# Padding the patch arrays to 112 rows and reordering the start and the routing of a fused embedding, attention and expert kernel

## The chip, the cores and the metric

The kernel runs on one core of one Trainium2 chip. The metric is the device time of one execution in microseconds. A core has TensorE (matrix products, whose clock is granted at 1.2 or 2.4 GHz), VectorE, ScalarE and GpSimd, and SyncE, which here only issues transfers. All transfers run on the core's 16 DMA engines.

## The reference

For 16 samples, each a picture of 3 x 96 x 96 values and a text of 128 tokens:

```python
x5 = concat([x, right, left, down, up], channels)      # the picture and four shifts by one pixel
t_img = (layernorm(patchify(x5, 16)) * gamma + beta) @ W + b   # 36 patches, 3840 -> 192
t_txt = embedding(tokens) * sqrt(192) + positions              # 128 tokens
h = concat([t_img, t_txt])                                     # 164 rows of 192 per sample
h = h + gated_linear_attention(h)                              # 12 heads, causal by running sums
x2 = norm(h)
e1, e2, w1, w2 = top2(softmax(x2 @ gate_w + gate_b))           # 8 experts, 768 wide
h = h + w1 * expert[e1](x2) + w2 * expert[e2](x2)              # gelu experts
h = h + spec * green_diag(clip(x2 @ v_w + v_b, -3, 3))         # a tridiagonal recurrence over the rows
```

Everything is float32.

## The kernel before, in words

The work goes through four stages. Each engine has one program written out by hand; the engines meet only through semaphores, and every engine takes its instructions in order.

**Start (to about 96 us).** SyncE's queue loads `patch_gb`, then the patch weights in five chunks (lines 310 to 313), then the picture windows `xwin` in two halves of the pictures (lines 314 to 316), all as arrays of `KP` = 108 rows: 2 column parities x 3 channels x 18 window rows. A row has 9 slices (`NK`). One weight chunk is 108 x 9 x 192 floats, one half of the windows 108 x 9 x 512 floats. ScalarE's queue loads tokens, constants and the small weights. VectorE turns tokens into one-hot operands (L1141 to L1145), then folds gain into weights, `weff` (L1150, then four chunks of nine operations, L1156), takes text rows out of PSUM (L1163), and folds squares of the windows (L1175): ScalarE squares a slice of 1024 columns (L451) into one of two buffers, VectorE adds it to `xss`. TensorE makes the sums over beta (L748), text rows (L756), gain sums (L767), and the patch product, eight groups of nine slices (L784). Before group 6 it needs the folded squares for 16 one-column passes (L780; a float32 product is two passes). Behind `square_sums` GpSimd clears rows (L380) and VectorE computes the image statistics (L1179 to L1212). Then come the weights of attention (L1228 to L1237), and GpSimd clears spare rows of `qk` with two memsets (L391, L393), which lie over the patch weights. VectorE norms the first rows (L1250, L1251), TensorE transposes and multiplies them (L825, L836), ScalarE applies a Tanh (L518).

**Attention (to about 300 us).** Not touched.

**Routing (about 308 to 357 us).** VectorE takes the logits and finds each row's two best experts. Then it selects the clipped values `v` for the recurrence (L1466 to L1473), makes the choices a 0/1 operand (L1482, L1486), TensorE counts ranks with two products (L1057, L1059), and VectorE turns them into places in the expert lists (L1498 to L1529). To invert the places, VectorE makes `where` (which tile, L1533), `carry` (row code and weight by tile, L1536, L1537) for all 48 slots, then `pick` (which row of the tile, L1542) in four quarters. TensorE multiplies pick by carry, 48 products of two passes (L1081), waiting for all of carry and then for each quarter of pick. Ahead of that stand the value products (L1068, L1070) and 24 filling products of no use but to keep its clock (`keep_clock`, L741). VectorE turns the result into the rows to read and to write (L1553 to L1559), and GpSimd gathers the first tiles (L415).

**Experts (to the end).** 48 tiles of 128 rows: transpose (L1092), two layers (L1100, L1104, L1126), gelu on ScalarE (L702), a scatter by GpSimd (L428). ScalarE copies the weights of the next expert (L690), by the expert numbers `eid` (L1550).

Of the kernel before, what the change touches and what calls it, by code (L numbers as in the profile page):

```python
# [10 lines left out]
D = 192  # L11
# [11 lines left out]
KP = 2 * CH * WIN  # L23
# [63 lines left out]
def early_fusion_block(nc, a, out):  # L87
# [10 lines left out]
    with ctx:  # L98
# [24 lines left out]
        xsq = p0[0:KP, 0:2 * PT].rearrange("p (u n) -> p u n", u=2)  # L123
# [247 lines left out]
        def _(pool):  # L371
# [5 lines left out]
            pool.wait_ge(s["squares_folded"], NK - 1)  # L377
# [12 lines left out]
            pool.wait_ge(s["weff_ready"], 1)  # L390
            P.memset(qk[64:128, 1, :], 0.0).then_inc(s["spare_cleared"], 1)  # L391
            pool.wait_ge(s["spare_cleared"], 1)
            P.memset(qk[64:128, 3, :], 0.0).then_inc(s["spare_cleared"], 1)  # L393
            pool.wait_ge(s["spare_cleared"], 2)
# [38 lines left out]
        def _(act):  # L433
# [14 lines left out]
            for k in range(NK):  # L448
                if k >= 3:
                    act.wait_ge(s["squares_folded"], k - 2)  # L450
                nc.scalar.activation(xsq[:, k % 2, :] if k else xss, xwin[:, k, :], ACT.Square,  # L451
                                     scale=C("root", KP)[:, k:k + 1]).then_inc(s["squares_ready"], 1)
# [13 lines left out]
            nc.scalar.activation(ln[:, 3, :], ln[:, 2, :], ACT.Sqrt, bias=eps_t[:, :]).then_inc(s["sd_ready"], 1)  # L466

# [268 lines left out]
        def _(pe):  # L736
# [36 lines left out]
            for g in range(PAIRS):  # L773
                if g % 4 == 0:
                    pe.wait_ge(s[f"windows_in{g // 4}"], 16)
                if g == PAIRS - 2:
                    pe.wait_ge(s["text_taken"], PAIRS)
                    pe.wait_ge(s["squares_folded"], NK - 1)
# [283 lines left out]

            pe.wait_ge(s["v_ready"], 1)
# [10 lines left out]

            keep_clock(bank[3], 24)
            per = 2 * SLOTS // CUTS
            pe.wait_ge(s["carry_ready"], 1)
            for n in range(2 * SLOTS):
                if n % per == 0:
                    pe.wait_ge(s["pick_ready"], n // per + 1)  # L1080
                last = nc.tensor.matmul(bank[6][:, 0:2 * TILES], pick[:, n, :], carry[:, n].rearrange("p c t -> p (c t)"),  # L1081
                                        start=n == 0, stop=n == 2 * SLOTS - 1)
            last.then_inc(s["lists_psum"], 1)
# [51 lines left out]
        def _(dve):  # L1135
            ch = Chain(dve, s["dve_chain"])
            V = nc.vector
            dve.wait_ge(s["constants_in"], 16)
            dve.wait_ge(s["tokens_in"], 16)

            ch.done(V.tensor_scalar(tokneg, tok_i, 0, 64.0, ALU.is_lt, ALU.mult))  # L1141
            ch.sync()
            ch.done(V.tensor_tensor(tok_f, tokneg, tok_i, ALU.add))
            ch.sync()
            V.tensor_scalar(tok_f, tok_f, 69.0, C("tok", 70), ALU.min, ALU.is_equal).then_inc(s["onehot_ready"], 1)  # L1145

            dve.wait_ge(s["patch_gb_in"], 16)
            V.tensor_copy(weff[:, :, D], C("mult", KP))
# [22 lines left out]
            for k in range(1, NK):  # L1171
                dve.wait_ge(s["squares_ready"], k + 1)
                if k >= 2:
                    dve.wait_ge(s["squares_folded"], k - 1)
                V.tensor_tensor(xss, xss, xsq[:, k % 2, :], ALU.add).then_inc(s["squares_folded"], 1)  # L1175
# [281 lines left out]
            ch.done(V.memset(vsel[:, :, :], 0.0))  # L1457
            ch.sync()
# [7 lines left out]
            ch.done(V.tensor_scalar(vtok[:, :], lg[:, :, NE], -3.0, 3.0, ALU.max, ALU.min))  # L1466
            ch.sync()
            vt = vtok[:, :].rearrange("p (i k) -> p i k", k=3)
            for half in range(2):
                at = B * half  # L1470
                V.tensor_copy(vsel[:, 2 * half, at:at + B].rearrange("p (i b) -> p i b", b=2), vt[:, :, 0:2])
                for b in range(2):
                    last = V.tensor_copy(vsel[64 * b:64 * b + 64, 2 * half + 1, at:at + B].rearrange("p (i b) -> p i b", b=2)[:, :, b],  # L1473
                                         vt[64 * b:64 * b + 64, :, 2])
            last.then_inc(s["v_ready"], 1)
# [3 lines left out]
            V.tensor_copy(beforeb[:, :], C("before"))  # L1479
            ch.done(V.memset(onesb[:, :], 1.0))  # L1480
# [50 lines left out]
            for w in range(2):  # L1531
                dve.wait_ge(s[f"x2_stored{w}"], 8 * PAIRS)
            ch.done(V.tensor_tensor(where[:, :, :], lohi_f[:, 1, :].unsqueeze(2).to_broadcast([128, 2 * SLOTS, TILES]),  # L1533
                                    C("steps").unsqueeze(1).to_broadcast([128, 2 * SLOTS, TILES]), ALU.is_equal))
            ch.sync()
            V.tensor_tensor(carry[:, :, 0, :], where[:, :, :], C("code").unsqueeze(2).to_broadcast([128, 2 * SLOTS, TILES]), ALU.mult)  # L1536
            V.tensor_tensor(carry[:, :, 1, :], where[:, :, :],  # L1537
                            wk[:, :, :].rearrange("p k s -> p (k s)").unsqueeze(2).to_broadcast([128, 2 * SLOTS, TILES]),
                            ALU.mult).then_inc(s["carry_ready"], 1)
            per = 2 * SLOTS // CUTS  # L1540
# [329 lines left out]
```

## Time and profile before

| what | us |
|---|---|
| median of 3 runs (602.55 to 608.26) | 606.32 |
| the profiled execution, its own time | 606.06 |
| its span | 604.0 |
| windows landed (last half) | 48.57 |
| patch product done | 75.20 |
| VectorE: text statistics, L1179 and L1182, 63.05 to 68.5 | 5.4 |
| VectorE before L1237: waits for TensorE's L809 | 1.25 |
| first expert tile's transpose starts | 356.78 |
| first layer of the second tile starts | 363.04 |
| one expert tile in the loop (TensorE) | 4.57 |
| last expert product ends | 564.1 |

The span runs from the first to the last instruction; the time has about 2 us more. The chain that ended last lies 65% on TensorE, 12% on VectorE and 12% in transfers. Times are from the start of the span; line numbers are those of the kernel before. A timeline row has the start and the time in us, the engine, the line and the operation, and in brackets the idle time before it and what ended it.

### The profile page before, as it was taken

To read this page: it belongs to the slowest core of one execution; us is meant where nothing else is said; L and a number is where in the kernel's file an instruction comes from. 1 tells how busy PE (TensorE), PEld (TensorE's weight loads), DVE (VectorE), ACT (ScalarE), POOL (GpSimd) and SP (SyncE) were. 2 spreads that over 40 slices of the span, in tenths; PEclk is the share of its full clock that TensorE was granted. 3 is DMA by queue.
4 is the path that set the end of the run, shared out by engine and by line. 5 is a ranking of instruction groups with operands and counts; after the bars stand their busy time and mean duration, and the time that the engine had idled before them with its cause. 6 is when DMAs were issued, how large, how long until landed. Compare 5 with 4: busy or idle time off the path is not lost.

```text
span 604.0 us, 12268 instructions
## 1 busy us (share of the span) xinstructions
PE 523.8 (87%) x4042; PEld 432.0 (72%) x4043; DVE 355.2 (59%) x1105; ACT 297.1 (49%) x724; POOL 154.0 (25%) x125
## 2 busy tenths in 40 slices
PE   1997878998988899999997969999999999999930
PEld 1997854544545677777664759999999999999930
DVE  0954984667565777777549824544574454455423
ACT  0006204565756555555430117676766767667610
POOL 0000222112110000000000033565556556556430
PEclk9999687999999999999997979999999999999985
DMA  8775000000000000000494011223223322322229
GB/s 222 275 241 189 0 1 1 0 1 2 1 1 1 2 22 21 22 22 21 152 426 163 0 34 21 46 40 44 48 40 42 46 46 39 46 43 41 35 26 290
DMA packets 29978, 40.95 MB, mean 68 GB/s; under 512 B 6002, under 2 KB 25752, under 8 KB 29484
## 3 DMA queue, kind: packets, MB, share of 16 engines
q1 hardware_dynamic: 17224, 26.54, 12.7%
q0 software_dynamic: 9216, 9.44, 10.7%
q10 hardware_dynamic: 3498, 4.46, 2.6%
q8 instruction: 21, 0.34, 0.2%
q14 instruction: 19, 0.16, 0.1%
HBM read 28.55 MB, written 11.87 MB: 67 GB/s over the span
## 4 chain that ended last, share of the span: by engine, by line
PE 65%; DVE 12%; DMA 12%; issue 4%; ACT 4%; SPq 1%; DVEq 0%; POOLq 0%; ACTq 0%
PE bank L1126 16%; DMA arena<-in_xwin_dram 7%; PE bank L741 5%; PE scores_ps L1100 5%; PE bank L1100 5%; PE bank L836 3%; PE scores_ps L1104 3%; PE bank L1104 3%; DMA planes<-place_a,place_c 3%; PE scores_ps L914 2%; DVE arena L1328 2%; PE bank L974 2%; PE bank L1081 2%; DVE rows L1175 2%; DVE arena L1250 2%
## 5 line engine op out<-in xcount | busy, mean ns | idle before, releaser
L1126 PE MATMUL bank<-arena,vx 128*128 x576 | 106.2, 335 | 0.0
L428 POOL DMA_INDIRECT planes<-place_a,place_c x48 | 78.0, 1624 | 92.7 <-ACT place_a L720 70.8
L1126 PEld LDWEIGHTS bank<-arena,vx 128*128 128x128 f32 x576 | 92.3, 190 | 5.7
L690 ACT ACTIVATE arena<-arena 128x1158 f32 x48 | 56.0, 1169 | 62.2 <-ACT vx L702 35.0
L415 POOL DMA_INDIRECT rows<-x_rows,place_c x48 | 47.6, 992 | 101.6 <-DVE place_c L1559 87.2
L1732 DVE TENSOR_TENSOR place_a<-bank,place_a 128x192 f32<-128x192 f32 x48 | 17.1, 357 | 79.2 <-PE bank L1126 64.8
L702 ACT ACTIVATE vx<-scores_ps,arena 128x128 f32<-128x128 f32 x144 | 39.7, 375 | 24.3 <-PE scores_ps L1104 24.3
L702 ACT ACTIVATE vx<-bank,arena 128x128 f32<-128x128 f32 x144 | 39.7, 374 | 15.1 <-PE bank L1104 15.1
L741 PE MATMUL bank<-cst,ones 128*128 128x384 f32 x106 | 40.0, 517 | 0.0
L1328 DVE TENSOR_TENSOR arena<-scores_ps,cst 128x876 f32<-128x876 f32 x32 | 34.1, 1066 | 6.9 <-PE scores_ps L917 6.6
L1100 PE MATMUL scores_ps<-vx,arena 128*128 128x128 f32 x288 | 37.3, 281 | 0.0
L836 PE MATMUL bank<-place_c,arena 128*128 128x320 f32 (+1 forms) x96 | 34.0, 519 | 2.7 <-DVE arena L1286 2.7
L1100 PE MATMUL bank<-vx,arena 128*128 128x128 f32 x288 | 36.1, 275 | 0.0
L1100 PEld LDWEIGHTS scores_ps<-vx,arena 128*128 128x128 f32 x288 | 35.3, 198 | 0.0
L1100 PEld LDWEIGHTS bank<-vx,arena 128*128 128x128 f32 x288 | 34.1, 192 | 0.0
L1355 DVE RECIPROCAL arena<-arena 64x164 f32<-64x164 f32 x16 | 18.7, 1170 | 24.7 <-ACT arena L604 24.7
L404 POOL TENSOR_TENSOR rows<-vx,place_a 128x360 f32<-128x360 f32 x8 | 6.4, 799 | 100.6 <-PE bank L941 81.9
L914 PE MATMUL scores_ps<-rows,arena 32*128 32x256 f32 x192 | 22.6, 423 | 8.5 <-ACT arena L586 6.3
L748 PE MATMUL bank<-arena 108*128 108x192 f32 x90 | 17.0, 354 | 14.0 <-DMA arena<-in_wpatch_dram 14.0
L1697 DVE COPY vx<-scores_ps 64x128 f32<-64x128 f32 x96 | 28.2, 294 | 1.4
L1695 DVE COPY vx<-scores_ps 128x128 f32<-128x128 f32 x48 | 14.0, 291 | 25.0 <-issue 17.6
L741 PEld LDWEIGHTS bank<-cst,ones 128*128 128x128 f32 x106 | 20.0, 201 | 11.4 <-issue 2.6
(300 smaller groups left out, 1083.7 us busy)
## 6 DMA issues: line engine op xcount, KB each, us to landing
arena<-in_w_dram SPq DMA_DIRECT2D x1, 4632.0 KB, 21.8
arena<-in_w_dram SPq DMA_DIRECT2D x1, 4608.0 KB, 14.8
arena<-in_xwin_dram SPq DMA_DIRECT2D x2, 1944.0 KB
arena<-in_wpatch_dram SPq DMA_DIRECT2D x5, 729.0 KB
planes<-zero SPq DMA_DIRECT2D x1, 2688.0 KB, 10.9
x_rows<-rows SPq DMA_DIRECT2D x8, 288.0 KB, 3.1
arena<-planes SPq DMA_DIRECT2D x4, 576.0 KB, 6.3
cst<-in_consts_dram ACTq DMA_DIRECT2D x1, 1050.0 KB, 13.2
```

The costliest lines, as they stand in the source:

```text
L415: pool.indirect_dma_start(out=xg[:, t % AHEAD, :], out_offset=None, in_=x2_rows, in_offset=bass.IndirectOffsetOnAxis(ap=from_row[:, t:t + ...
L428: pool.indirect_dma_start(out=planes, out_offset=bass.IndirectOffsetOnAxis(ap=to_row[:, t:t + 1].bitcast(U32), axis=0), in_=y2[:, t % 4, : ...
L690: A.activation(w1s[:, w, :], w1[:, ds(e * W1C, W1C)], ACT.Copy).then_inc(s["w1_copied"], 1)
L702: ins = A.activation(hT[:, w, 128 * c:128 * (c + 1)], bank[1 + 2 * w + c % 2][:, 128 * (c // 2):128 * (c // 2 + 1)], ACT.Gelu_apprx_tanh, ...
L741: nc.tensor.matmul(at[:, 0:384], ones[:, :], cst[:, 0:384], start=True, stop=True)
L836: ins = nc.tensor.matmul(bank[4 + n % 2][:, 0:TW], lhsT, wtok[at, f, :], start=late is None, stop=late is not None)
L914: nc.tensor.matmul(bank[r][:, 0:2 * NT], qk[at, 2 + c, q * L + NI:(q + 1) * L], qm[at, w, c, b].rearrange("p k n -> p (k n)"), start=True, ...
L1100: nc.tensor.matmul(bank[1 + 2 * w + c % 2][:, 128 * (c // 2):128 * (c // 2 + 1)], w1s[:, w, 128 * c:128 * (c + 1)], xgT[:, w, 0:128], star ...
L1104: last = nc.tensor.matmul(bank[1 + 2 * w + c % 2][:, 128 * (c // 2):128 * (c // 2 + 1)], w1s[lo:lo + 64, w, col:col + 128], xgT[lo:lo + 64 ...
L1126: last = nc.tensor.matmul(bank[5 + w][:, 0:D], hT[:, w, 128 * c:128 * (c + 1)], w2[:, c, ds(e0 * D, D)], start=c == 0, stop=c == FC - 1)
L1328: V.tensor_tensor(S[:, n % 2, :, 0:wide], scores_ps[:, :].rearrange("p (r n) -> p r n", r=STRIPS)[:, :, 0:wide], C("mask").unsqueeze(1).to ...
L1697: last = V.tensor_copy(xgT[lo:lo + 64, j % 2, 128:256], bank[0][64:128, 128:256])
```

## The change

- `KP` becomes 112: `KR` = 108 rows with content and four of zeros, in `xwin`, `wpatch`, `patch_gb` and all that is made from them.
- Squares go by halves of the pictures: nine slices of 512 columns of the first half, then of the second, with four buffers instead of two.
- VectorE starts with the first weight chunks; the token choices come behind the second chunk.
- GpSimd clears the spare rows as soon as beta sums and `weff` are done, ahead of its wait for the squares.
- ScalarE gets a Tanh on one column that nobody uses, behind its last square root.
- Routing: the value selection and its products move behind the lists; two constant copies move ahead; `where`, `carry` and `pick` are made by quarters of 12 slots; 14 filling products instead of 24 stand ahead of the lists, four behind; the rows to read come straight from the bank in one operation, and the rows to write have a semaphore of their own.

```diff
-KP = 2 * CH * WIN
+KR = 2 * CH * WIN
+KP = -(-KR // 16) * 16
...
-        xsq = p0[0:KP, 0:2 * PT].rearrange("p (u n) -> p u n", u=2)
+        xsq = p0[0:KP, 0:2 * PT].rearrange("p (u n) -> p u n", u=4)
...
-            pool.wait_ge(s["squares_folded"], NK - 1)
+            pool.wait_ge(s["zero_ready"], 1)
+            pool.wait_ge(s["beta_sums"], 1)
+            pool.wait_ge(s["weff_ready"], 1)
+            P.memset(qk[64:128, 1, :], 0.0).then_inc(s["spare_cleared"], 1)
+            pool.wait_ge(s["spare_cleared"], 1)
+            P.memset(qk[64:128, 3, :], 0.0).then_inc(s["spare_cleared"], 1)
+            pool.wait_ge(s["spare_cleared"], 2)
+            pool.wait_ge(s["squares_folded"], 2 * (NK - 1))
...
+                if t == 0:
+                    pool.wait_ge(s["targets_ready"], 1)
...
-            for k in range(NK):
-                if k >= 3:
-                    act.wait_ge(s["squares_folded"], k - 2)
-                nc.scalar.activation(xsq[:, k % 2, :] if k else xss, xwin[:, k, :], ACT.Square,
+                half = slice(PT // 2 * n, PT // 2 * (n + 1))
+                for k in range(NK):
+                    c = (NK - 1) * n + k - 1
+                    if k and c >= 4:
+                        act.wait_ge(s["squares_folded"], c - 3)
+                    nc.scalar.activation(xsq[:, c % 4, :] if k else xss[:, half], xwin[:, k, half], ACT.Square,
...
+            nc.scalar.activation(vtok[:, 0:1], eps_t[:, :], ACT.Tanh)
...
-            pe.wait_ge(s["v_ready"], 1)
...
-            keep_clock(bank[3], 24)
+            keep_clock(bank[3], 14)
             per = 2 * SLOTS // CUTS
-            pe.wait_ge(s["carry_ready"], 1)
             for n in range(2 * SLOTS):
                 if n % per == 0:
                     pe.wait_ge(s["pick_ready"], n // per + 1)
...
+            pe.wait_ge(s["v_ready"], 1)
...
+            keep_clock(bank[3], 4)
...
             for q in range(1, SHIFTS):
+                if q == 2:
+                    token_choices()
...
+            for n in range(2):
+                half = slice(PT // 2 * n, PT // 2 * (n + 1))
+                for k in range(1, NK):
+                    dve.wait_ge(s["squares_ready"], NK * n + k + 1)
+                    if k >= 2:
+                        dve.wait_ge(s["squares_folded"], (NK - 1) * n + k - 1)
+                    V.tensor_tensor(xss[:, half], xss[:, half], xsq[:, ((NK - 1) * n + k - 1) % 4, :], ALU.add).then_inc(s["squares_folded"], 1)
...
+            for n in range(CUTS):
+                at = slice(per * n, per * (n + 1))
+                V.tensor_tensor(where[:, at, :], ...).then_inc(s["where_ready"], 1)
+                dve.wait_ge(s["where_ready"], n + 1)
+                V.tensor_tensor(carry[:, at, 0, :], where[:, at, :], ...)
+                V.tensor_tensor(carry[:, at, 1, :], where[:, at, :], ...)
+                V.tensor_tensor(pick[:, at, :], ...).then_inc(s["pick_ready"], 1)
...
             dve.wait_ge(s["lists_psum"], 1)
+            V.tensor_scalar(from_row[:, :], bank[6][:, 0:TILES], -1.0, 0.0, ALU.add, ALU.max).then_inc(s["lists_ready"], 1)
             ch.done(V.tensor_copy(lists[:, 0:2, :], bank[6][:, 0:2 * TILES].rearrange("p (c t) -> p c t", c=2)))
             ch.sync()
             ch.done(V.scalar_tensor_tensor(lists[:, 2, :], lists[:, 0, :], 0.0, C("away"), ALU.is_equal, ALU.mult))
-            ch.done(V.tensor_scalar(lists[:, 3, :], lists[:, 0, :], -1.0, 0.0, ALU.add, ALU.max))
             ch.sync()
-            ch.done(V.scalar_tensor_tensor(to_row[:, :], lists[:, 0, :], -1.0, lists[:, 2, :], ALU.add, ALU.add))
-            V.tensor_copy(from_row[:, :], lists[:, 3, :]).then_inc(s["lists_ready"], 1)
+            V.scalar_tensor_tensor(to_row[:, :], lists[:, 0, :], -1.0, lists[:, 2, :], ALU.add, ALU.add).then_inc(s["targets_ready"], 1)
```

## Rows read from the trace of the kernel before

**Rows 1.** Chain of waits at the start (start us, us, what)

```profile
4.95 43.62 DMA arena<-in_xwin_dram
```

**Rows 2.** Windows (stretch, its length, busy us of each engine, PEclk, DMA share, GB/s)

```profile
6.00:8.00 2.00, 0.00 (x0) 0.00 (x0) 0.00 (x0) 0.00 (x0) 0.00 (x0) 1.00 1.03 271
13.00:28.00 15.00, 14.04 (x73) 13.78 (x74) 12.95 (x24) 0.00 (x0) 0.00 (x0) 1.00 0.79 275
302.60:318.00 15.40, 15.16 (x73) 9.37 (x70) 7.51 (x85) 5.21 (x10) 0.00 (x0) 1.00 1.01 430
```

**Rows 3.** Timeline of TensorE at the start

```profile
13.10 10.88 PE L748 MATMUL bank<-arena 108*128 108x192 f32 x54 [13.10 <-DMA arena<-in_wpatch_dram]
...
39.32 17.96 PE L784 MATMUL scores_ps<-arena 108*128 108x193 f32 x108
63.27 3.54 PE L780 MATMUL bank<-ones,rows 108*128 108x1 f32 x16 [6.00 <-DVE rows L1175]
66.68 8.52 PE L784 MATMUL bank<-arena 108*128 108x193 f32 x36
...
92.01 3.62 PE L836 MATMUL bank<-place_c,arena 128*128 128x320 f32 x8
```

**Rows 4.** Timeline of VectorE at the start

```profile
14.67 1.22 DVE L1141 TENSOR_SCALAR rows<-vx 70x2048 f32<-70x2048 int32 x1 [14.67 <-DMA cst<-in_consts_dram]
...
21.58 12.51 DVE L1156 SCALAR_TENSOR_TENSOR arena<-arena 108x192 f32<-108x192 f32 x36
...
55.26 7.87 DVE L1175 TENSOR_TENSOR rows<-rows 108x1024 f32<-108x1024 f32 x6 [0.52 <-DVE rows L1175]
...
69.38 1.52 DVE L1196 TENSOR_SCALAR arena<-arena 128x6 f32<-128x6 f32 x1
...
86.16 2.37 DVE L1250 TENSOR_SCALAR arena<-h,mv,ln 128x128 f32<-128x128 f32 x1
...
90.89 0.33 DVE L1250 TENSOR_SCALAR arena<-h,mv,ln 128x128 f32<-128x128 f32 x1
```

**Rows 5.** Timeline of GpSimd at the start

```profile
66.93 3.94 POOL L380 MEMSET rows<- 128x4608 f32 x1 [65.76 <-PE bank L780]
...
86.17 2.28 POOL L391 MEMSET arena<- 64x2624 f32 x1 [14.68 <-issue]
```

**Rows 6.** Timeline of ScalarE at the first token products

```profile
95.67 0.62 ACT L518 ACTIVATE arena<-bank,ln 128x128 f32<-128x128 f32 x2 [1.48 <-PE bank L836]
```

**Rows 7.** Windows of 2 us early in attention

```profile
100.00:102.00 2.00, 1.13 (x6) 0.80 (x6) 1.41 (x4) 0.39 (x2) 0.18 (x1) 1.00 0.00 0
102.00:104.00 2.00, 2.00 (x7) 0.84 (x6) 0.20 (x1) 0.67 (x4) 0.00 (x0) 0.56 0.00 0
```

**Rows 8.** Chain of waits from the filling products to the second expert tile

```profile
323.54 17.67 PE bank L741 x48
341.21 10.70 PE bank L1081 x96
...
352.70 0.19 DVE place_c L1559
...
353.80 2.85 DMA rows<-x_rows,place_c
...
359.26 2.54 PE scores_ps L1100 x12
...
363.04 1.34 PE bank L1100 x12
```

**Rows 9.** Timeline of VectorE in the routing

```profile
318.18 0.18 DVE L1466 TENSOR_SCALAR vtok<-arena 128x24 f32<-128x24 f32 x1
...
319.97 0.56 DVE L1482 TENSOR_TENSOR place_b<-ixf,cst 128x384 f32<-128x384 f32 x1
...
329.24 2.56 DVE L1533 TENSOR_TENSOR rows<-place_b,cst 128x2304 f32<-128x2304 f32 x1
...
336.77 6.75 DVE L1542 TENSOR_TENSOR rows<-place_b,cst 128x1536 f32<-128x1536 f32 x4
```

More of the change, by code:

```diff
@@ L389, in _ @@
             pool.wait_ge(s["attn_weights_ready"], 1)
[L390 to L394, printed above, removed]
             for i in range(PAIRS):
@@ L1060, in _ @@
                              start=True, stop=True).then_inc(s["ranks_psum"], 1)
+            keep_clock(bank[3], 14)
+            per = 2 * SLOTS // CUTS
+            for n in range(2 * SLOTS):
+                if n % per == 0:
+                    pe.wait_ge(s["pick_ready"], n // per + 1)
+                last = nc.tensor.matmul(bank[6][:, 0:2 * TILES], pick[:, n, :], carry[:, n].rearrange("p c t -> p (c t)"),
+                                        start=n == 0, stop=n == 2 * SLOTS - 1)
+            last.then_inc(s["lists_psum"], 1)
             pe.wait_ge(s["v_ready"], 1)
@@ L1137, in _, with token_choices @@
             V = nc.vector
[L1138 to L1145, printed above, removed]
+            def token_choices():
+                dve.wait_ge(s["constants_in"], 16)
+                dve.wait_ge(s["tokens_in"], 16)
+                ch.done(V.tensor_scalar(tokneg, tok_i, 0, 64.0, ALU.is_lt, ALU.mult))
+                ch.sync()
+                ch.done(V.tensor_tensor(tok_f, tokneg, tok_i, ALU.add))
+                ch.sync()
+                V.tensor_scalar(tok_f, tok_f, 69.0, C("tok", 70), ALU.min, ALU.is_equal).then_inc(s["onehot_ready"], 1)
+                V.tensor_copy(weff[:, :, D], C("mult", KP))
             dve.wait_ge(s["patch_gb_in"], 16)
-            V.tensor_copy(weff[:, :, D], C("mult", KP))
             dve.wait_ge(s["patch_weights_in0"], 16)
@@ L1457, in _ @@
             ch.done(V.memset(vsel[:, :, :], 0.0))
+            ch.done(V.tensor_copy(beforeb[:, :], C("before")))
+            ch.done(V.memset(onesb[:, :], 1.0))
             ch.sync()
@@ L1550, in _ @@
             V.tensor_scalar(eid[:, :], eidf[:, :], NE - 1.0, None, ALU.min).then_inc(s["eid_ready"], 1)
+            ch.done(V.tensor_scalar(vtok[:, :], lg[:, :, NE], -3.0, 3.0, ALU.max, ALU.min))
+            ch.sync()
+            vt = vtok[:, :].rearrange("p (i k) -> p i k", k=3)
+            for half in range(2):
+                at = B * half
+                V.tensor_copy(vsel[:, 2 * half, at:at + B].rearrange("p (i b) -> p i b", b=2), vt[:, :, 0:2])
+                for b in range(2):
+                    last = V.tensor_copy(vsel[64 * b:64 * b + 64, 2 * half + 1, at:at + B].rearrange("p (i b) -> p i b", b=2)[:, :, b],
+                                         vt[64 * b:64 * b + 64, :, 2])
+            last.then_inc(s["v_ready"], 1)
             dve.wait_ge(s["lists_psum"], 1)
+            V.tensor_scalar(from_row[:, :], bank[6][:, 0:TILES], -1.0, 0.0, ALU.add, ALU.max).then_inc(s["lists_ready"], 1)
             ch.done(V.tensor_copy(lists[:, 0:2, :], bank[6][:, 0:2 * TILES].rearrange("p (c t) -> p c t", c=2)))
```

48 lines of the change are left out of this document (11 added, 37 removed).

## The prediction

> **What bounds the kernel now.** I read the chain of waits first, then the timeline of each engine in its two stretches that are not steady work, then the windows for clock and DMA. From 362.67 us to the scatter's tail the chain is TensorE at 4.57 us a tile, and the change touches nothing there. It touches two other stretches.
>
> The start: the chain is one DMA, the picture windows, landing at 48.57 us [rows 1]. Then ScalarE squares and VectorE folds nine slices, eight folds in step at 1.33 us [rows 4], until 63.13 us. TensorE, which needs the folded squares for its 16 one-column products, has been idle since 57.28 us and comes back at half clock: 36 passes of the patch product take 8.52 us, where 108 took 17.96 [rows 3], so 237 ns against 166. The rest of the start is VectorE's statistics, and then the first normed rows: two of VectorE's operations take 2.37 us instead of 0.33 beside GpSimd's clearing of spare rows, each time as long as that memset [rows 4, 5].
>
> The routing: TensorE runs 48 filling passes until 341.21 us and the 96 list passes until 351.91 [rows 8]. Yet the operands were ready earlier: VectorE ended the last `carry` at 336.8 us and has the first `pick` quarter 1.7 us later [rows 9]. So the filling ends last, not the operands.
>
> **The change part by part.**
>
> *112 rows.* In 13 to 28 us the 16 DMA engines are 0.79 busy at 275 GB/s; a load of 128 rows in 302.6 to 318 keeps them 1.01 busy at 430 [rows 2]. 0.79 of 16 is 12.6, so some four engines stand nearly idle while 108 rows come in. The Trainium skill (DMA: Bandwidth & Descriptors, "Why a DMA increments its semaphore by 16 and not by 1") has a copy spread over the largest number of engines up to 16 that divides the slowest dimension: 12 for 108 rows and 16 for 112. By that rule the trace agrees (12.6). By the share, some twelve engines carry SyncE's loads, and ScalarE's smaller ones use all. By the shapes SyncE's queue loads 7.75 MB, 646 KB on each of twelve; with 112 rows on sixteen it is 502 KB. ScalarE's loads, by their shapes, add some 216 KB to each. The busiest engine so has 718 instead of 862 KB: 0.833. Of the 46.6 us from 2 us on this leaves 39, a landing at 41 us instead of 48.57. Bounds: no gain in rate (then 3.7% more bytes, 50 us), and 0.75 times 1.037 of the time (38 us). I take 41. The first weights (TensorE's first pass, 13.10 us [rows 3]) come by the same kind of sum at 11.2. Matmuls with 112 instead of 108 rows have the same columns: nothing.
>
> *Token choices behind the first weights.* VectorE now starts at 14.67 us, on the constants, and runs 19.4 us without a gap to 34.09 [rows 4]. Later it starts with the first weights (11.2), waits about 1 us for the second chunk, and has the same work: `weff` is ready at about 31.6, 2.5 us sooner (bounds: 0 when the loads are no faster, 3.5 when the second chunk is there). The patch product follows it by 5.2 us as now: 36.9, six groups done at 54.9 instead of 57.28.
>
> *Squares by halves.* A fold of 512 columns is estimated from the one of 1024 (1.24 us busy, of which 1.07 for the columns, 0.09 between) at 0.80 us: sixteen take 12.8 us against 10.7. But they no longer wait for the last window. VectorE is free at about 38 us, the first half of the windows is there by then; folds end at 50.8, inside TensorE's patch product. ScalarE, which now keeps pace with 1.33 us a slice with two buffers, has four and half the columns, and stays ahead. So TensorE has no idle time and keeps its clock: sums 54.9 to 57.2 (3.54 us now, at half clock), last two groups at 166 ns a pass to 63.2. That end was 75.20: 12.0 us sooner.
>
> *What is late next.* VectorE's text statistics (5.4 us behind the folds, table of the profile) end at 56.3, before the sums at 57.2. Then GpSimd's 3.94 us clearing [rows 5] starts, which now ends at 70.87 and holds one VectorE operation until 70.90 [rows 4]; it will hold it until 61.25. All that follows keeps its length, so the image statistics and the attention weights come 9.65 us sooner. Behind them VectorE now waits 1.25 us for TensorE's value bias, which is late by its filling (table of the profile); with TensorE ahead that goes: the first normed row starts at 75.2 instead of 86.16, 10.95 us sooner.
>
> *Spare rows cleared sooner.* The two memsets move to 31.6 to 36.3 us. VectorE then does text rows out of PSUM, and the folds begin behind. Now three rows take from 86.16 to 91.5, 5.3 us; the third, free of the memsets, has its two operations in 0.55 [rows 4], so three take 1.6: 3.7 us sooner. Should the memsets block VectorE there, it moves the folds by up to 4.6 us, against 4.1 that TensorE leaves, and the statistics to just before the clearing's end: up to 1 us. The Trainium skill (SBUF — State Buffer, the rules on the shared port pair) has the lock only for an operation in a two-port mode, or with two SBUF inputs against a GpSimd operation that reads; a memset reads nothing. By it the cost is nothing. I take nothing too, since the rows show a block only of operations from SBUF to SBUF.
>
> *Dummy Tanh.* It moves a table load. Now that load is done 1.48 us before ScalarE has its operand [rows 6]: worth 0 (bounds -0.3 to 0.3).
>
> *Clock after it.* TensorE is idle 3.06 us before its first transposes and then runs 8 passes in 3.62 us [rows 3] at the low clock. With about 2 us of idle it should keep the clock: 1.0 us (0 to 2).
>
> Start: 10.95 + 3.7 + 1.0 = 15.7 us.
>
> *Routing.* Between 318.18 and 319.97 stand the value selection, a subtraction, two casts and two constant copies [rows 9]; the subtraction and the casts stay, some 0.4 of 1.8 us, so 1.4 goes. TensorE then idles only 2.0 us before the rank products instead of 3.4, and should keep the full clock for ranks and filling, which the rank products pay with 0.1. `where` starts at 327.7 instead of 329.24. The order by quarters: three full operations take 7.53 us, four picks 6.75 [rows 9]. A quarter has 0.79 + 2 x 0.66 + 1.67 = 3.78 us (columns at their present rate, 0.06 us fixed each, 0.13 for the wait). Bounds 3.5 (no fixed cost) and 4.0. Ready at 331.5, 335.3, 339.1, 342.8. TensorE's filling, 28 passes behind the ranks at 320.5, ends by 330.8 even at today's mean of 0.368 us, of which a part is at half clock [rows 8]; the list passes take 0.111 us each [rows 8], 2.7 a quarter, so VectorE is the bound and TensorE ends 2.7 us behind the last quarter: 345.6 instead of 351.91. Row numbers straight from the bank need one small operation (0.19, as the cast there, to 0.3) instead of a chain from 351.91 to 352.89: 0.7 us. GpSimd issues 0.91 us later as now, the gather takes 2.85 [rows 8], and it lands at 349.7. TensorE has the moved value products (1.4 us) and 8 filling passes (2.6 us) until 349.7: nothing. Queued on VectorE behind the lists are targets, spec, and the value copy, which wait for nothing late; GpSimd needs the targets only at its first scatter, behind the first tile. The expert numbers now come at 344.2, the two weight copies (2.2 us) by 347.5, in time. First tile: 349.8 instead of 356.78, 6.95 us. And it is at full clock: from 356.78 to 362.67 now (12 passes in 2.54 us against 1.34 [rows 8]), 3.9 us then: 2.0.
>
> Routing: 6.95 + 2.0 = 8.95 us (with the bounds of a quarter 8 to 10).
>
> **Sum.** 606.06 (the profiled execution, span 604.0) less 24.6 gives 581.4; the median shown, 606.32, is 0.3 above it. I say 582.
>
> **Rivals.**
> A. The rows don't bring the other four engines, or engines bring no rate: in 6 to 8 us share is 1.03 and the rate still 271 GB/s [rows 2]. For it speaks this row, against it the 430 of the 128-row load. Then the windows land at 50 us, `weff` at 34.1; the second half's folds end at 58, sums at 60.3: 3.1 us later than above. Time 585.
>
> B. The clock falls in the quarters. TensorE would be busy 2.7 of 3.8 us. For it: with 1.13 of 2 us busy in 100 to 102 us the clock went from 1.00 to 0.56 [rows 7]. Against: quarters have gaps of 1.1 us only. At half clock a pass takes about 0.21 us as those of the first tile do [rows 8], a quarter 5.1 us, more than VectorE's 3.8: up to 5 us in the lists and 2 to 3 in filling and first tile. Time 585 to 590, say 588.
>
> C. Slower: the loads with 112 rows stream worse, all sixteen engines slowing each other. The windows' landing hides until about 47 us; from there each us costs one. It decides only when they land later than 71.5 us, 1.5 times today's time. At 75 us the time is 610. Nothing in the rows says so.
>
> **How the numbers follow.** Forecast 0.66, A 0.14, B 0.17, C 0.03. The forecast's own range, from the bounds above, is 577 to 586; A and most of B lie below 591, so the range is 577 to 591. A measurement of this kernel tells about 1% from no change: faster by more than that (below 600.3) 0.96; within 1% 0.02; slower 0.02.
>
> **What would show it.** Right: DMA share near 1.0 in 13 to 28 us; six patch groups done near 55 us with no idle time before the sums; first normed rows near 75 us at 0.33 us each; last list pass near 330 us on the shifted clock (345.6 less 15.7), in four bursts; granted clock 1.00 from the ranks to the loop; 4.57 us a tile unchanged. Wrong: share still 0.79 (A), clock 0.5 in the bursts (B), folds blocked by a memset, or weight copies ending after the gather.

## The result, and the profile after

The changed kernel takes 582.70 us, the median of four runs (581.54 to 583.76), against 605.94 us (602.55 to 608.26) for the kernel before beside it. The ratio is 0.962 with a 95% interval of 0.957 to 0.967. The forecast was 582.0. The profiled execution took 581.54 us with a span of 579.5 us, against 606.06 and 604.0. The kernel before also has faster executions at a higher clock: beside the experiments below it took 595.16 to 607.05 us with mean granted clocks of 0.967 down to 0.951 (one execution of 1193.08 us apart), and its profiled execution, at 0.952, is among the slow ones, so a part of the 24.5 us between the two traces is that execution's clock.

Three marks divide the gain. The last search for a chosen expert begins at 302.74 us and ends at 302.90; before, the same instruction ended at 318.15, so the start gave 15.2 us. From there to the first layer of the second expert tile are 36.5 us (339.37), where it was 44.9 (363.04 [rows 8]), so the routing gave 8.4 us. The remaining 0.8 us of span lies in the scatters' tail: before, the scatter at 566.23 us took 5.16 us and held up the next one; the one that answers to it, at 542.72 us, held up nothing. Nothing in the change touches it. 15.2 + 8.4 + 0.8 is 24.4, and the spans differ by 24.5.

One entry of the table of the profile before is to be read otherwise: 564.1 us is where the chain leaves TensorE for the scatters, which follow one another to the end. TensorE's last expert product ends at 579.55 us there, and at 555.88 us in the changed kernel.

The chain of waits after (start us, us, what):

```profile
5.36 41.06 DMA arena<-in_xwin_dram
...
327.64 2.93 PE bank L1076 x24
331.72 2.97 DMA rows<-x_rows,place_c
341.58 2.15 PE bank L1134 x12
346.16 2.15 PE bank L1134 x12
```

The chain still begins with the windows, now landing at 46.42 us [rows 1]. The 96 list passes in one piece [rows 8] are gone from it: only the last quarter of them stands there. Two tiles are 4.58 us apart, as before.

The windows after (stretch, its length, busy us of each engine, PEclk, DMA share, GB/s):

```profile
13.00:28.00 15.00, 13.28 (x76) 12.26 (x75) 12.66 (x28) 0.00 (x0) 0.00 (x0) 1.00 1.04 279
...
74.00:76.00 2.00, 0.28 (x2) 0.17 (x2) 1.90 (x8) 0.12 (x1) 0.00 (x0) 0.78 0.01 4
76.00:82.00 6.00, 5.81 (x16) 2.90 (x17) 0.92 (x5) 1.98 (x7) 1.40 (x1) 0.50 0.00 1
...
318.00:320.00 2.00, 2.00 (x12) 2.00 (x11) 2.00 (x3) 0.00 (x0) 0.00 (x0) 0.50 0.00 0
320.00:322.00 2.00, 2.00 (x16) 2.00 (x16) 1.97 (x3) 0.00 (x0) 0.00 (x0) 0.78 0.01 4
322.00:330.00 8.00, 6.75 (x59) 6.42 (x58) 7.67 (x16) 0.18 (x1) 0.00 (x0) 1.00 0.00 0
```

The first line is the surprise. The share of the DMA engines went from 0.79 to 1.04, as forecast, and the rate from 275 to 279 GB/s [rows 2], hardly at all. The clock fell to 0.50 at the first token products as before, and for some 4 us in the quarters.

TensorE at the start and in the routing (start us, busy us, line, operation, idle time and its releaser):

```profile
37.43 17.96 PE L792 MATMUL scores_ps<-arena 112*128 112x193 f32 x108
55.23 1.84 PE L788 MATMUL bank<-ones,rows 112*128 112x1 f32 x16
56.93 6.15 PE L792 MATMUL bank<-arena 112*128 112x193 f32 x36
...
77.67 3.71 PE L844 MATMUL bank<-place_c,arena 128*128 128x320 f32 x8
...
304.97 9.19 PE L749 MATMUL bank<-cst,ones 128*128 128x384 f32 x28
316.24 7.23 PE L1076 MATMUL bank<-vx,rows 128*128 128x96 f32 x48 [2.08 <-DVE rows L1545]
...
327.64 2.92 PE L1076 MATMUL bank<-vx,rows 128*128 128x96 f32 x24 [0.88 <-DVE rows L1545]
```

These answer to [rows 3] and [rows 8]. The six idle microseconds before the 16 column sums are gone; the sums take 1.84 us for 3.54, the 36 passes behind them 6.15 for 8.52. In the routing TensorE now waits for VectorE (`rows L1545`, the `pick` quarters) and not for its own filling.

VectorE in the same stretches:

```profile
10.19 1.96 DVE L1159 TENSOR_TENSOR arena<-arena 112x1728 f32<-112x1728 f32 x1 [10.19 <-DMA arena<-in_wpatch_dram]
15.17 3.05 DVE L1167 SCALAR_TENSOR_TENSOR arena<-arena 112x192 f32<-112x192 f32 x9 [3.02 <-DMA arena<-in_wpatch_dram]
...
40.03 6.27 DVE L1188 TENSOR_TENSOR rows<-rows 112x512 f32<-112x512 f32 x8 [1.34 <-ACT rows L458]
47.81 6.27 DVE L1188 TENSOR_TENSOR rows<-rows 112x512 f32<-112x512 f32 x8 [1.51 <-ACT rows L458]
53.99 4.25 DVE L1192 BATCH_NORM_STATS2 st<-h 128x6 f32<-128x192 f32 x16
...
60.33 0.92 DVE L1209 TENSOR_SCALAR arena<-arena 128x6 f32<-128x6 f32 x1
...
75.17 0.34 DVE L1263 TENSOR_SCALAR arena<-h,mv,ln 128x128 f32<-128x128 f32 x1
...
318.24 1.75 DVE L1545 TENSOR_TENSOR rows<-place_b,cst 128x1536 f32<-128x1536 f32 x1
...
322.03 1.75 DVE L1545 TENSOR_TENSOR rows<-place_b,cst 128x1536 f32<-128x1536 f32 x1
```

Read them beside [rows 4]. The first weights are there at 10.19 us, and VectorE waits 3.02 us for the second chunk. The folds are two groups of eight, each begun as its half of the windows lands; the first normed row starts at 75.17 us instead of 86.16, at 0.34 us an operation instead of 2.37. `L1209` is still held, by GpSimd's clearing (57.28 to 61.22), for 0.92 us. The two `pick` lines stand 3.79 us apart: that is a quarter.

### The profile page after: what moved, and what is told of

Read it like the earlier page. It is cut to its first block, busy times and chain, and to the rows that moved or that the text cites. A ratio compares the mean times of both kernels' runs of the same rounds, so it can differ in the third digit from the quotient of the medians.

```text
span 579.5 us, 12279 instructions
## 1 busy us (share of the span) xinstructions
PE 511.0 (88%) x4030; PEld 422.1 (73%) x4031; DVE 352.7 (61%) x1121; ACT 298.7 (52%) x734; POOL 153.9 (27%) x125
## 4 chain that ended last, share of the span: by engine, by line
PE 59%; DVE 18%; DMA 11%; issue 5%; ACT 4%; SPq 1%; ACTq 0%; DVEq 0%; POOLq 0%
PE bank L1134 16%; DMA arena<-in_xwin_dram 7%; PE bank L1108 5%; PE scores_ps L1108 5%; PE bank L1112 3%; PE scores_ps L1112 3%; PE bank L844 3%; PE scores_ps L922 3%; DMA planes<-place_a,place_c 2%; DVE arena L1341 2%; PE bank L749 2%; PE bank L982 2%; DMA arena<-planes 1%; PE scores_ps L854 1%; PE bank L949 1%
## 5 line engine op out<-in xcount | busy, mean ns | idle before, releaser
L698 ACT ACTIVATE arena<-arena 128x1158 f32 x48 | 56.0, 1169 | 62.2 <-ACT vx L710 35.8
L1108 PE MATMUL scores_ps<-vx,arena 128*128 128x128 f32 x288 | 36.1, 275 | 0.0
L844 PE MATMUL bank<-place_c,arena 128*128 128x320 f32 (+1 forms) x96 | 32.6, 502 | 3.1 <-DVE arena L1299 3.1
L749 PE MATMUL bank<-cst,ones 128*128 128x384 f32 x94 | 34.3, 497 | 0.0
L1108 PEld LDWEIGHTS scores_ps<-vx,arena 128*128 128x128 f32 x288 | 34.0, 192 | 0.0
L400 POOL TENSOR_TENSOR h<-h,attn_bias 128x576 f32<-128x576 f32 x8 | 12.4, 1554 | 70.0 <-DVE arena L1264 70.0
L756 PE MATMUL bank<-arena 112*128 112x192 f32 x90 | 17.5, 355 | 11.9 <-DMA arena<-in_wpatch_dram 11.8
```

Of the source, the lines that this page charges most:

```text
L698: A.activation(w1s[:, w, :], w1[:, ds(e * W1C, W1C)], ACT.Copy).then_inc(s["w1_copied"], 1)
L749: nc.tensor.matmul(at[:, 0:384], ones[:, :], cst[:, 0:384], start=True, stop=True)
L844: ins = nc.tensor.matmul(bank[4 + n % 2][:, 0:TW], lhsT, wtok[at, f, :], start=late is None, stop=late is not None)
L1108: nc.tensor.matmul(bank[1 + 2 * w + c % 2][:, 128 * (c // 2):128 * (c // 2 + 1)], w1s[:, w, 128 * c:128 * (c + 1)], xgT[:, w, 0:128], star ...
```

## The experiments

Twelve experiments ran, in three sets of four, each set on one chip beside runs of the kernel before. The ratios below are against these runs (599.9, 601.4 and 598.9 us by the ratios), and so are not to be compared with the 0.962 above. Edits are against the changed kernel. The changed kernel itself was timed on another chip, and the kernel of 128 rows took 578.67 us in one set and 579.98 in another, so differences under 1.5 us between single kernels are not claimed; what a stage takes is read from their traces. "..." in an edit stands for lines left out.

### 108 rows again

```diff
-KP = -(-KR // 16) * 16
+KP = KR
```

> The changed kernel with patch arrays of 108 rows again. Theory 1 (the load's rate does not depend on how many DMA engines carry it: 279 GB/s at share 1.04 in 13 to 28 us of the changed kernel, 275 at 0.79 before): share back to about 0.8, rate still about 275, windows land between 45 and 49 us instead of 46.4, TensorE's patch product still hides it, time within 1.5 us of the changed kernel's 582.7. Theory 2 (sixteen engines are worth a part of the time): windows land at 50 us or later, time 585 or more.

583.13 us (582.63 to 583.62, four runs), ratio 0.972 (0.963 to 0.981), 0.4 us more than the change. Its windows:

```profile
13.00:28.00 15.00, 15.00 (x80) 14.95 (x80) 12.73 (x26) 0.00 (x0) 0.00 (x0) 1.00 0.79 285
```

The share is back at 0.79, the rate is as good as with 112 rows, and the windows land at 47.3 us instead of 46.4. The first normed row is at 76.13 us, 0.96 later. Both lie inside what kernels of 112 rows with the same start show: in the changed kernel and the kernels with the routing of before, the old filling and whole operands (below), the windows land between 46.4 and 47.7 us and the first normed row starts between 75.2 and 76.7 us. So the padding to 112 rows is not shown to be worth anything; the start's gain comes from the rest of the change.

### 128 rows

```diff
-KP = -(-KR // 16) * 16
+KP = 128
```

> Patch arrays of 128 rows, 20 of them zeros. If 112 rows stream badly because seven rows for each engine lie across the memory's rows less evenly than eight do (theory: row count), share stays 1.0 and the rate in 13 to 28 us rises to 320 GB/s or more, towards the 430 of the weights' load; windows land at 44 us or sooner. If the rate has to do with the loads themselves and not with their row count (theory: pieces), it stays 265 to 290 GB/s, the 14% more bytes make the windows land at 49 to 51 us, and the time is 2 to 4 us longer than the changed kernel's.

578.67 us, one run. Its windows:

```profile
13.00:28.00 15.00, 15.00 (x86) 15.00 (x85) 14.27 (x33) 0.00 (x0) 0.00 (x0) 1.00 1.04 380
```

At the same share of 1.04 the engines move 380 GB/s instead of 279. The windows land at 38.35 us although 14% more bytes come. The row count therefore sets the rate, not the number of busy engines and not the size of the pieces, which are the same here. Of the 8 us by which the windows come sooner little is kept: their landing was hidden already. The first normed row is at 74.21 us, 1.0 us sooner, and that comes with the first weights (`weff` ready at 30.6 us for 32.35); the clearing and TensorE's filling hold the rest.

### The windows in one piece for each row and half

```diff
-xwin = arena1[...].rearrange("p (k n) -> p k n", k=NK)
+xwin = arena1[...].rearrange("p (u k n) -> p u k n", u=2, k=NK)
...
```

The array in DRAM is laid out in the same order, so a half of a row is one piece of 18 KB, not nine of 2 KB.

> 112 rows; the windows are laid out so that each half of a row is one piece of 18 KB on both sides instead of nine of 2 KB. Theory pieces: the rate from 28 us on rises from 264 GB/s to 350 or more and the windows land at 40 to 42 us instead of 46.4; the folds' end moves from 54.1 to about 49, and the time falls by less than 1 us, since VectorE then waits for GpSimd's clearing, which the patch product times. Theory that something else limits the load: the rate stays at 265 and the landing at 46 us; time unchanged.

586.86 us (586.39 to 588.26, four runs), ratio 0.979 (0.970 to 0.988): some 4 us slower than the change. The rate is unchanged, 282 GB/s in 13 to 28 us, and the last window lands at 44.95 us for 46.4. But ScalarE begins its squares only at 44.2 us, where it began at 37.4. ScalarE, VectorE and TensorE in this kernel:

```profile
28.27 15.84 ACTq L447 DMA_DIRECT2D spec<-in_spec_dram  x1
44.20 1.28 ACT L457 ACT_TABLE_LOAD   x1 [44.05 <-issue]
```
```profile
46.86 12.44 DVE L1187 TENSOR_TENSOR rows<-rows 112x512 f32<-112x512 f32 x16 [7.57 <-ACT rows L457]
```
```profile
38.01 17.88 PE L791 MATMUL scores_ps<-arena 112*128 112x193 f32 x108
59.45 2.57 PE L787 MATMUL bank<-ones,rows 112*128 112x1 f32 x16 [3.56 <-DVE rows L1187]
61.88 8.82 PE L791 MATMUL bank<-arena 112*128 112x193 f32 x36
```

It is not the windows that ScalarE waits for. TensorE's patch product, which waits for the first half too, starts at 38.01 us without idle time, and the trace has the first half landed at 35.8 us, 9.1 us ahead of the second, as with 2 KB pieces (9.2). ScalarE is still issuing its own last load, `spec`, which stands ahead of the squares in its program: that one instruction takes 15.84 us here, to 44.11, and 13.28 in the changed kernel, to 35.08. Why it takes longer was not tried. All sixteen folds now follow each other behind the late squares, TensorE idles 3.56 us, and comes back at the low clock (8.82 us for 6.15). That the whole lands 1.5 us sooner is worth nothing: the halves pay only when ScalarE is free to square the first one as it lands.

### Squares of whole windows again

```diff
-for n in range(2): for k in range(NK): ... xwin[:, k, half], scale=...   # u=4 buffers
+for k in range(NK): ... xwin[:, k, :], scale=...                        # u=2 buffers
```

> The changed kernel with squares of 1024 columns after both halves of the windows, two buffers. Windows land at 46.4 us; table load 1.3 and first squares 2.2 us, eight folds in step at 1.33 us end at about 61; TensorE is idle from 55.2, comes back at half clock, and the patch product ends near 73 instead of 62.9. Theory: the halves are worth most of the start's gain, time 588 to 592. Rival (the load's end is what counts, the halves hide little): within 2 us of the changed kernel.

589.61 us (588.01 to 591.97, four runs), ratio 0.982 (0.973 to 0.991): about 7 us slower. TensorE at the end of its patch product:

```profile
61.63 3.55 PE L786 MATMUL bank<-ones,rows 112*128 112x1 f32 x16 [5.25 <-DVE rows L1184]
65.04 8.51 PE L790 MATMUL bank<-arena 112*128 112x193 f32 x36
```

This is [rows 3] again, 1.6 us sooner: idle before the sums, then both groups at the low clock, and the product ends at 73.5 us for 62.9. The halves are the largest single part of the start.

### The start of the change with the routing of before

The routing's code on TensorE, VectorE and GpSimd is that of before: value products ahead of 24 fillings (48 passes), `where` and `carry` whole, row numbers through `lists`.

```diff
-            keep_clock(bank[3], 14)
+            keep_clock(bank[3], 24)
...
+            pe.wait_ge(s["carry_ready"], 1)
...
```

> The changed kernel with the whole routing of the kernel before (value selection first, whole operands, 24 filling products, chain of four operations to the row numbers). The sum of the prediction's two stretches: the start's gain stays (normed rows at 75.2 us, logits' end near 302.9), and the routing costs 8.5 to 9.5 us more; time 591 to 592.5. Rival: part of the routing's gain came from the start (TensorE's clock, other landing times), then it is under 590.

589.88 us (589.32 to 590.53, four runs), ratio 0.981 (0.973 to 0.989): 7.2 us more than the change, where I had expected 8.5 to 9.5. It lies just in the range of the rival, and the chain of waits shows why:

```profile
307.85 16.40 PE bank L747 x48
324.25 10.70 PE bank L1087 x96
336.83 2.74 DMA rows<-x_rows,place_c
```

The 48 filling passes took 16.40 us, not 17.67 [rows 8]: a part of the old routing's cost was the clock it happened to run at. Search to second tile is 44.36 us, 7.9 more than in the changed kernel.

### The spare rows cleared late again

```diff
-            P.memset(qk[64:128, 1, :], 0.0)   # behind weff_ready
...
+            P.memset(qk[64:128, 1, :], 0.0)   # behind attn_weights_ready
...
```

Both memsets are moved, with their waits.

> The two memsets of the spare rows stand behind the attention weights again. Theory: four of the first six row operations take about 2.3 us or wait, the three rows take 5.3 instead of 1.6 us, time 3.7 us longer, 586 to 587. Rival: with TensorE's clock already low at that place nothing else is late, and ScalarE and TensorE hide a part: under 585.

586.10 us, one run, 3.4 us more. VectorE, and GpSimd beside it:

```profile
75.12 2.37 DVE L1261 TENSOR_SCALAR arena<-h,mv,ln 128x128 f32<-128x128 f32 x1
...
77.48 2.38 DVE L1261 TENSOR_SCALAR arena<-h,mv,ln 128x128 f32<-128x128 f32 x1
```
```profile
75.13 2.28 POOL L392 MEMSET arena<- 64x2624 f32 x1 [13.34 <-issue]
77.47 2.31 POOL L394 MEMSET arena<- 64x2624 f32 x1
```

Each pair of row operations lasts about as long as a memset, and the first products start at 80.97 us instead of 77.67, 3.3 later. The same memsets at 32.5 to 37.1 us in the changed kernel, beside VectorE's work out of PSUM, hold nothing.

### The quarters with the old filling

```diff
-            keep_clock(bank[3], 14)
+            keep_clock(bank[3], 24)
```

> 24 filling products ahead of the lists instead of 14, quarters kept. Filling ends near 320.7 us, when two quarters are ready; TensorE at full clock catches up (48 passes in 5.3 us) and waits for the last quarter at 327.6 as now. Theory (the last quarter of VectorE ends last, filling has five us of room): lists end at 330.6 us, time unchanged within 1 us, and the granted clock stays 1.00 where it fell to 0.50 in 317 to 321 us. Rival (the filling itself was the cost before): 5 us or more longer.

585.53 us, one run. TensorE in the routing:

```profile
304.12 17.34 PE L749 MATMUL bank<-cst,ones 128*128 128x384 f32 x48
321.29 10.86 PE L1076 MATMUL bank<-vx,rows 128*128 128x96 f32 x96
```

The lists end at 332.1 us for 330.57, although this run was 0.85 us ahead at the choices, so the filling costs 2.4 us. The granted clock was 1.00 in 317 to 321 us as expected, but it fell among the filling passes instead (0.50 in 306 to 308 us). The expectation was mis-sized: the fourth quarter is ready at 326.7 us here, but behind the filling stand all 96 passes, 10.9 us, so room ends at about 319 and not when the operands do. It confirms the cause: with 24 products the filling ends last.

### Whole operands with the short filling

```diff
-                V.tensor_tensor(where[:, at, :], ...)   # and carry, in the loop over quarters
...
+            V.tensor_tensor(where[:, :, :], ...)        # and carry, ahead of the loop
```

> 14 filling products, but where and carry made for all 48 slots before the first quarter of pick. Theory: first pick at 321.5 us, TensorE idle for 7 us before it and at half clock for its first 25 to 35 passes, lists end near 335 instead of 330.6, time 4 to 5 us longer (586 to 588). Rival: the shorter filling was all of the gain and the order by quarters nothing: within 1.5 us.

588.04 us, one run, 5.3 us more. TensorE's list passes:

```profile
322.56 13.38 PE L1076 MATMUL bank<-vx,rows 128*128 128x96 f32 x96 [7.48 <-DVE rows L1546]
```

TensorE idles 7.48 us and starts the lists at half clock (0.50 from 318 to 326 us). VectorE ends its last `pick` at 327.5 us, as in the changed kernel (327.6); what is late is its first, and TensorE, which has all 96 passes ahead of it then, ends at 335.95. Counted from the last search, that is 32.1 us for 27.7, so 4.5 of the 5.3 us lie here and the rest ahead of the search. With the old filling it is 30.1 us, with the whole routing of before 32.4. Neither edit does it alone: with 24 fillings TensorE starts the lists late for its filling, with whole operands for VectorE.

### 120 rows

```diff
-KP = -(-KR // 16) * 16
+KP = 120
```

> Patch arrays of 120 rows: fifteen engines with eight rows each, if the rows are dealt out in equal shares. Theory (eight rows per engine stream well, seven and nine do not): the rate in 13 to 28 us is 340 to 380 GB/s at a share of about 0.95, windows land at 38 to 41 us. Rival (only sixteen engines or all 128 rows reach the high rate): the rate stays at 270 to 300 GB/s, windows land at 47 to 50 us.

592.84 us, one run. Its windows:

```profile
13.00:28.00 15.00, 11.37 (x54) 10.66 (x53) 11.26 (x21) 0.00 (x0) 0.00 (x0) 1.00 0.99 238
28.00:40.00 12.00, 12.00 (x64) 12.00 (x65) 9.68 (x26) 0.00 (x0) 4.11 (x2) 0.86 0.99 210
```

My theory of the rate, that an engine moving eight rows of the destination is fast and one moving seven is slow, fell: 120 rows give 238 and then 210 GB/s, less than 108 or 112. The halves land at 46.65 and 57.9 us. Four row counts stand, 275 to 285, 266 to 279, 238 and 380 to 383 GB/s for 108, 112, 120 and 128, and no rule that I tried gives them all.

### 128 rows timed, the rows cleared later, and the filling moved

The first repeats the 128 rows with more runs. The second moves GpSimd's clearing of `rows` behind its first bias addition, since it holds `L1209` in every kernel above. The third has also less filling ahead of the value bias, and some behind it:

```diff
-            keep_clock(bank[3], 5)
+            keep_clock(bank[3], 1)
...
+            keep_clock(bank[2], 2)   # behind value_bias_turned
```

> The kernel of 128 rows again, timed. Theory: the 2.6 us that VectorE gains on its folded weights and the patch product with it stay, time 578 to 580.5. Rival: the single time of 578.7 was a low one, time over 581.

> 128 rows, and GpSimd's 3.94 us clearing moved behind its first bias addition, where VectorE waits for products. Theory (the clearing holds VectorE's operation at L1209 for 3 us): the first group's statistics end 3 us sooner; behind them TensorE's filling until 72.7 us becomes the last, so the normed rows start at 73.5 to 74 instead of 74.2 and the time falls by under 1 us. Rival (the clearing was the bound all the way): 2.5 to 3 us.

> As the kernel with the later clearing, but one filling product instead of five ahead of the value bias and two behind it. Theory: the value bias no longer waits for filling, normed rows start at 71 to 72 us, TensorE keeps its full clock for the first products, time 575.5 to 577.5. Rival: with less filling the clock falls as in the changed kernel (first eight products 3.5 us instead of 2.0), time 578 or more.

They took 579.98 us (579.62 to 580.76, four runs; ratio 0.968, 0.961 to 0.975), 579.58 us (577.90 to 580.28, four runs; 0.968, 0.961 to 0.975) and 574.34 us (573.80 to 575.53, six runs; 0.959, 0.954 to 0.964). The first two are as expected, the third is 1.2 us under its range. In the first the clearing holds VectorE, as its timeline shows:

```profile
56.01 3.14 DVE L1209 TENSOR_SCALAR arena<-arena 128x6 f32<-128x6 f32 x1
```

With it moved, `L1209` takes 0.17 us, and the statistics are 3 us sooner, but the time is the same within the spread of the runs. TensorE in the second kernel shows what is late next, and in the third what became of it:

```profile
66.56 4.49 PE L749 MATMUL bank<-cst,ones 128*128 128x384 f32 x10
70.89 0.58 PE L817 MATMUL bank<-cst,bvc 96*128 96x96 f32 x4
73.03 0.95 PE L833 MATMUL scores_ps<-cst,arena 128*128 128x128 f32 x4 [1.56 <-DVE arena L1264]
```
```profile
66.09 0.81 PE L749 MATMUL bank<-cst,ones 128*128 128x384 f32 x2
68.58 0.69 PE L817 MATMUL bank<-cst,bvc 96*128 96x96 f32 x4 [1.68 <-DVE bvc L1243]
69.10 2.56 PE L749 MATMUL scores_ps<-cst,ones 128*128 128x384 f32 x4
```

The value bias waited for ten filling passes; now it waits 1.68 us for VectorE, and the first normed row comes at 70.32 us instead of 72.37. The last search ends 2.25 us sooner. The rest of the 5.2 us is not the edit's alone: in the routing, which is the same in both, the profiled execution of the third runs the first layer of the first tile in 1.50 us, the other two at half clock (2.69 and 2.74 us), and search to second tile is 36.4 instead of 38.1 us. The clock fell in the third too (0.86 in 297 to 309 us), but among the filling passes, where VectorE ended last. This kernel is the best here, 8 us below the change.

## Why the prediction was right

The time was forecast to 0.7 us, by terms of which most were right. Two were wrong: the landing of the windows, whose error was covered, and the clock at the first products, whose gain came from another place.

| step | forecast | measured |
|---|---|---|
| windows land | 41 | 46.42 |
| DMA share, 13 to 28 us | near 1.0 | 1.04 |
| first weights land | 11.2 | 10.2 |
| wait for the second chunk | 1 | 3.02 |
| `weff` ready | 31.6 | 32.35 |
| six patch groups done | 54.9 | 55.39 |
| folds end | 50.8 | 54.08 |
| text statistics end | 56.3 | 59.4 |
| patch product ends | 63.2 | 62.9 |
| clearing ends, `L1209` free | 61.25 | 61.25 |
| first normed row | 75.2 | 75.17 |
| three normed rows | 1.6 | 1.6 |
| one quarter on VectorE | 3.78 | 3.80 |
| lists end, behind the last search | 27.5 | 27.7 |
| start, gain | 15.7 | 15.2 |
| routing, gain | 8.95 | 8.4 |

**The landing, a wrong step.** The forecast worked out that the busiest engine would carry 0.833 of its bytes and took the time to follow. The share followed and the rate did not; rival A's mechanism is what happened, though not its landing of 50 us, and 108 rows show it from the other side. The Trainium skill (DMA: Bandwidth & Descriptors, "Why a DMA increments its semaphore by 16 and not by 1") gives the number of engines, the largest up to 16 that divides the rows. By that rule the shares agree: 0.79 at 108 rows, 1.04 at 112, 0.99 at 120, for which it gives 12, 16 and 15 engines. It was my own addition that more engines carry more bytes in a second.

**Why it cost nothing.** Rival A priced a landing at 50 us with 3.1 us. Of the windows' 46.42 the forecast itself said that landing is hidden until about 47. Halves made it so: the second half of the squares starts at 46.44 us, its folds end at 54.08, and the sums start at 55.23 with no idle. The folds' lateness of 3.3 us moved the text statistics to 59.4, and there GpSimd's clearing, which follows TensorE's sums, held VectorE until 61.25 in any case. The first prices past the margin are those of the other kernels: at 57.9 us (120 rows) the time is 592.84 us, 10.1 over the change, where one for one beyond 47 gives 10.9. That load is rival C's, one that streams worse, though far from the 71.5 us at which it would have decided.

**Halves of the squares.** The mechanism and the size were right: no idle time before the sums and the clock kept, 0.80 us a fold as estimated. The kernel without halves is 7 us slower, and its product ends 10.6 us later.

**Spare rows.** Forecast 3.7 us, measured by undoing 3.4 (one run). No text row was longer beside the memsets; the folds began only behind them (40.03 us, the memsets end at 37.12), so they were not put to the test. By the Trainium skill (SBUF — State Buffer, "SBUF: two separate sides", the rule on the shared port pair) a memset, which reads nothing, locks VectorE only where that is in a two-port mode. This fits the traces, which show the block at `TENSOR_SCALAR` from SBUF and none at the text rows out of PSUM, nor at the two small two-input additions beside the clearing (at 59.93 and 60.13 us, 0.17 us each).

**The clock at the first products, a step that failed in its place.** It was to be kept, for 1.0 us, since idle time would be about 2 us. Idle was 2.02 and 1.72 us, the clock 0.78 and then 0.50, and the eight passes took 3.71 us as before (3.62 [rows 3]). The gain came 10 us later. Two lines of TensorE in the kernel before, with `L836`, and the two that answer to them after, with `L844`:

```profile
102.56 0.74 PE L836 MATMUL bank<-place_c,arena 64*128 64x320 f32 x1
...
103.27 2.58 PE L836 MATMUL bank<-place_c,arena 128*128 128x320 f32 x4
```
```profile
88.53 0.81 PE L844 MATMUL bank<-place_c,arena 128*128 128x320 f32 x2
89.78 0.78 PE L844 MATMUL bank<-place_c,arena 128*128 128x320 f32 x2 [0.45 <-DVE arena L1299]
```

Before, the clock fell a second time at 102 us [rows 7]; after, it stays at 1.00 from 82 us to the last search. 2.58 us became 1.59 of work. Between the first products and the last search the after kernel is 0.9 us shorter, and this is where their granted clocks differ. The kernel of 108 rows says that this is not an effect of the reordering: its clock fell again (0.50 in 90 to 92 us), the same four passes took 2.64 us, and the stretch is 1.0 us longer than in the changed kernel; in the other eleven experiments it did not fall. Why is open; the sum was right here by luck.

**Routing.** Order by quarters, its length and the bound on VectorE were right. The table's 27.5 us are the forecast's 345.6 less 318.15, its 27.7 are 330.57 less 302.90. The gather took 2.97 us, TensorE waited 0.67 us for it, and the weight copies were done 2.6 us ahead of its landing. The clock did fall, 0.50 in 318 to 320 us, as rival B had it; but it recovered by 322, ahead of the last quarter, and its price was hidden since VectorE was the bound: two quarters took 7.23 us on TensorE beside 7.6 on VectorE. Undoing the routing costs 7.9 us in this stretch and 7.2 in the time, less than 8.4, as the filling ran at a better clock there. Undoing one of its parts costs 2.4 (filling) or 4.5 us (quarters) at the end of the lists.

**Dummy Tanh.** The load went to 72.62 us, and ScalarE then waited 2.87 us for TensorE's first products: worth nothing, as said.

**The base.** The sum starts from one execution of the kernel before, 606.06 us at a granted clock of 0.952. Beside the experiments that kernel took 595.16 us at 0.967 and 605.83 at 0.951, a spread of the size of the largest terms here, while the changed kernel stayed within 581.54 to 583.76. How much of the 24.6 us taken off is the clock of that execution is not shown, beyond the filling's 1.27 us (17.67 less 16.40); against its time beside the experiments, 599 to 601 us as the ratios have it, the change is worth 16 to 19 us, if the changed kernel is no slower on those chips.

## What to carry to other kernels

A landing that is late by several microseconds may cost nothing, and one that comes sooner may bring nothing: find first which engine ends last behind it, and at what landing that changes. Look also at what stands ahead in the program of the engine that is to use it: a load that ScalarE itself issues kept it from its squares for 8 us after the windows were there. Where a wait goes, look for the next one and remove the two together; clearing rows later alone brought less than 1 us, and with the filling moved 5.6, some 1.7 of which is the clock's. Filling products that keep the clock belong behind the product that somebody waits for, not ahead of it. When a load is slow, try the full 128 rows before anything finer.

## What the runs showed of the hardware

- The rate of a load into SBUF depends on its number of rows, and not on the busy share: 275 to 285 GB/s with 108 rows (share 0.79), 266 to 279 with 112 (1.03 to 1.04), 238 with 120 (0.99), 380 to 383 with 128 (1.04), each in 13 to 28 us. Other placements of the rows weren't tried, so the cause stays open.
- Two transfers on one queue landed 9.1 us apart in 18 KB pieces and 9.2 us apart in 2 KB pieces, at the same rate. ScalarE's instruction that issues a load of 384 KB beside them took 15.84 and 13.28 us, in which ScalarE does nothing else.
- The granted clock is not the same for the same code. The kernel of 128 rows was profiled twice: its eight first passes of `L844` took 1.98 and 3.23 us, and its 12 passes of the first tile's first layer 1.50 and 2.69 us, with 36.5 and 38.1 us from the last search to the second tile. That is 1.7 us in a time of 580 between two executions of one kernel, which an engineer could take for the effect of an edit.
